# A two-layer macaron network on one core: bulk clears taken out, shared products moved behind the tiles and into the next stage, row scatters and rankings reordered

## The chip, the cores and the metric

The kernel runs on 1 core of one Trainium2 chip. The metric is device time in microseconds from the first to the last instruction of the program and what lies around it; lower is better. Before the change it takes 794.21 us (median of 3 runs, 793.47 to 795.93).

## The reference

Input: 8 sequences of 256 tokens with 256 features, f32, so T = 2048 tokens. Six blocks follow each other, each with a layer norm ahead of it and a residual added behind it. Cut to what matters:

```python
x = x + 0.5 * ffn0(norm(x))     # stage 0: 8 experts, top 2, inner 176; 2 shared experts (352)
x = x + hgrn(norm(x))           # stage 1: gated recurrence along each sequence
x = x + 0.5 * ffn0(norm(x))     # stage 2: the same weights as stage 0
x = x + 0.5 * ffn1(norm(x))     # stage 3: 16 experts, top 2, inner 128; 1 shared expert (128)
x = x + attention(norm(x))      # stage 4
x = x + 0.5 * ffn1(norm(x))     # stage 5: the same weights as stage 3

# ffn, for each token: sigmoid scores, the 2 best experts (with a bias), weights normalised
out = sum_e gate[t, e] * (silu(x @ W1[e]) * (x @ W3[e])) @ W2[e] + shared(x)
shared(x) = (silu(x @ S1) * (x @ S3)) @ S2
```

The order of the six blocks in the kernel is `f0, h, f0, f1, a, f1`.

## The kernel before

**Stages.** `stages` holds the six blocks. Those with experts are called mixtures; `f0` is the wide one (8 experts; 3 chunks of the shared expert's 352 columns, `nk` = 3) and `f1` the narrow one (16 experts, `nk` = 1). So there are two wide stages (0 and 2) and two narrow ones (3 and 5). All five engines have their own queue of instructions, written out by hand in one function each (`sp`, `pool`, `act`, `pe`, `dve`); they wait for each other on counting semaphores. What is late on one engine holds up all that is written behind it.

**Ranking.** A mixture first goes over the tokens in NG = 4 groups of 512. Per group: VectorE takes the new x (`arrive`; in it `combine` adds the results of the stage before, and `shared_add` adds the shared expert's products out of PSUM), ScalarE and VectorE normalise into `XN`, TensorE transposes into `XT` (line 1088), computes the router's logits (1103, 1120), VectorE chooses the two best experts of each token (`choose`), TensorE counts with a triangular matrix how many tokens of the same expert come before (`positions`, lines 1128 and 1131), and VectorE makes a slot number of that (`place`, semaphore `slotted`). Each expert owns a region of SPACE = 2176 rows in a buffer in device memory, `x_rows`.

**Scatters.** GpSimd writes each token's normalised row to its two slots: 8 indirect DMAs of 128 rows per group, 32 per stage (line 664). `in_turn` puts waits ahead of some: in a wide stage, ahead of groups 1 and 2 for the transposed logits two groups on, in group 3 for the ninth shared product (`up` 9) and for the first down product.

**Shared expert.** `shared_up(n)` is one chunk of one group: a gate half (`shared_gate`) and an up half (`shared_rest`), on TensorE (line 1145); ScalarE's SiLU (806) and VectorE's product (2004, `shared_hidden`) follow. A wide stage has 12 of them. 11 (`HELD_UP`) stand between the steps of the ranking and ahead of the tiles, the last behind the tiles. `shared_down(g)` (1173) is the down product of group g, 4 tiles of 3 chunks in a wide stage; groups 0 and 1 stand ahead of the tiles, 2 and 3 behind them.

**Lists and tiles.** `tile_lists` and `copy_lists` (VectorE, and TensorE at 1184) turn the counts into the list of tiles of 128 rows: `FULL` tiles of one expert (28 wide, 24 narrow), and then one tile per expert made of two halves of 64 rows, 36 and 40 tiles in all. SyncE reads starts out of SBUF into registers (line 568) and loads the rows of tile j from `x_rows` (595, halves 599 and 600) into a ring of R = 8 buffers; row j waits until tile j - 8 has been transposed, and every fourth for `dest`, a destination list of VectorE. The transposes of the gathered rows are line 1376 (wide) and 1254 (narrow), the experts' products 1387, 1406, 1416 (wide) and 1302, 1323 (narrow). Results are scattered by GpSimd and loaded back by SyncE (637, 638) for the next stage's `combine`.

**Clears.** The last tile of an expert may read rows that no token wrote, behind the expert's end. Those have to be numbers. In stage 0 SyncE reads the 8 ends into registers and writes 128 rows of zeros behind each (557 to 561). Behind stage 0's tiles it clears all 16 regions for the later stages (639 to 643); GpSimd waits for the lower 8 ahead of stage 2's scatters and for the upper 8 ahead of stage 3's.

## Time and profile before

| | |
|---|---|
| median of 3 runs | 794.21 us (793.47 to 795.93) |
| profiled execution, whole time | 796.67 us |
| its span, first to last instruction | 794.6 us |
| TensorE busy (PE) | 708.9 us, 89% |
| VectorE (DVE), ScalarE (ACT), GpSimd (POOL) busy | 57%, 49%, 37% |
| mean granted TensorE clock | 0.953 of 2.4 GHz |

How to read it: the profile is one execution. Engines are named PE (TensorE), DVE (VectorE), ACT (ScalarE), POOL (GpSimd), and SPq (the queue of SyncE, which issues DMAs). A row gives the start, the time, the engine, the source line and what is written from what; the bracket at its end is the time in which the engine was idle before it, and what ended that. An f32 product shows two instructions for each one in the code, so a whole shared product is x8. The stages lie about here in the span: first wide stage 0 to 174 us, recurrence to 244, second wide stage to 409, first narrow stage to 545, attention to 690 (its end interleaved with the next ranking), last narrow stage to the end. TensorE's granted clock is either 1.2 or 2.4 GHz; the slices of the page give it in tenths:

```profile
PEclk9999999999999998999985999999999998899996
```

### The profile page before, as it was taken

What the parts mean: (1) busy time and instruction counts of PE and PEld (TensorE: products, weight loads), DVE (VectorE), ACT (ScalarE), POOL (GpSimd) and SP (SyncE); (2) the same over time, 40 slices, a digit from 0 to 9 for tenths busy, and PEclk for the clock granted to TensorE, in tenths of its full rate; (3) what the DMA queues carried; (4) which work ended last, traced back from release to release, by engine and by line L of the source; (5) the groups of instructions that cost most, each with busy time, mean ns of one, the idle gap of its engine ahead of it and who ended that gap; (6) DMA issues with size and microseconds to landing.
All of it is one profiled execution on the core that took longest, in us unless ns stands there. A gap on an engine that the chain in (4) does not pass through costs nothing. (4 is left out here: it accounts for less than half of the span.)

```text
span 794.6 us, 14310 instructions
## 1 busy us (share of the span) xinstructions
PE 708.9 (89%) x4174; PEld 459.7 (58%) x4174; DVE 450.1 (57%) x1792; ACT 389.4 (49%) x955; POOL 294.2 (37%) x312
## 2 busy tenths in 40 slices
PE   5998999989999997999977699998899988789991
PEld 3446666464455455666453378656677765468651
DVE  5562333359866561333369743338997866563338
ACT  3831444324545711434246446535788877446530
POOL 0473244412212571343506745550011132655550
PEclk9999999999999998999985999999999998899996
DMA  8944344369999993444287355525000011345529
GB/s 286 327 162 127 91 144 125 101 229 352 351 351 351 352 352 108 122 137 123 86 309 318 130 160 169 159 95 192 1 1 1 1 57 37 116 157 169 155 87 316
DMA packets 102202, 137.19 MB, mean 173 GB/s; under 512 B 12240, under 2 KB 91152, under 8 KB 101520
## 3 DMA queue, kind: packets, MB, share of 16 engines
q1 hardware_dynamic: 88688, 98.52, 39.8%
q0 software_dynamic: 13440, 37.77, 13.2%
q8 instruction: 36, 0.59, 0.3%
q14 instruction: 38, 0.31, 0.1%
HBM read 57.41 MB, written 78.84 MB: 171 GB/s over the span
## 5 line engine op out<-in xcount | busy, mean ns | idle before, releaser
L664 POOL DMA_INDIRECT f_result_rows<-arena x152 | 146.3, 962 | 186.1 <-ACT arena L858 167.0
L664 POOL DMA_INDIRECT slot_rows<-XN,slots x128 | 124.3, 971 | 139.8 <-DVE slots L1861 77.4
L1145 PE MATMUL bank<-XT,f_s 128*128 128x512 f32 (+1 forms) x256 | 124.3, 634 | 0.5 <-DMA f_s<-in_f_s 0.5
L1387 PE MATMUL bank<-w,arena 128*128 (+1 forms) x352 | 97.7, 480 | 0.0
L851 ACT ACTIVATE arena<-bank 128x128 f32<-128x128 f32 (+1 forms) x152 | 45.0, 296 | 98.2 <-PE bank L1387 57.9
L858 ACT ACTIVATE arena<-bank 128x256 f32<-128x256 f32 x152 | 54.5, 383 | 61.4 <-PE bank L1416 46.7
L1302 PE MATMUL bank<-w,arena 128*64 (+1 forms) x448 | 81.9, 386 | 0.1
L1145 PEld LDWEIGHTS bank<-XT,f_s 128*128 128x128 f32 (+1 forms) x256 | 48.5, 198 | 57.4 <-issue 56.6
L1387 PEld LDWEIGHTS bank<-w,arena 128*128 128x128 f32 (+1 forms) x352 | 50.5, 175 | 29.0 <-issue 9.8
L2147 DVE TENSOR_TENSOR arena<-arena,bank 128x176 f32<-128x176 f32 (+2 forms) x108 | 26.6, 274 | 70.2 <-ACT arena L851 69.0
L1302 PEld LDWEIGHTS bank<-w,arena 128*64 128x64 f32 (+1 forms) x448 | 53.0, 161 | 13.9 <-issue 1.6
L1173 PE MATMUL bank<-f_s,arena 128*128 128x256 f32 (+1 forms) x256 | 57.8, 381 | 2.4 <-DVE arena L1949 1.4
L1173 PEld LDWEIGHTS bank<-f_s,arena 128*128 128x128 f32 (+1 forms) x256 | 48.0, 189 | 13.0 <-issue 4.7
L806 ACT ACTIVATE arena<-bank 128x512 f32<-128x512 f32 (+1 forms) x32 | 19.1, 596 | 63.0 <-PE bank L1145 62.8
L2004 DVE TENSOR_TENSOR arena<-arena,bank 128x512 f32<-128x512 f32 (+1 forms) x32 | 21.9, 685 | 46.4 <-ACT arena L806 45.6
L1323 PE MATMUL bank<-w,arena 128*64 (+1 forms) x224 | 45.2, 383 | 2.6 <-DVE arena L2109 2.6
L2156 DVE COPY arena<-bank 128x192 f32<-128x192 f32 x72 | 22.4, 352 | 42.3 <-PE bank L1397 42.3
L744 POOL TENSOR_TENSOR X<-X,a_bo 128x512 f32<-128x512 f32 x8 | 10.1, 1268 | 86.0 <-ACT arena L1001 86.0
L1088 PE MATMUL bank<-ident,XN 128*128 128x128 f32 x192 | 33.3, 295 | 9.4 <-ACT XN L761 5.8
L1406 PE MATMUL bank<-w,arena 128*128 (+2 forms) x176 | 37.6, 384 | 3.2 <-DVE arena L2156 3.2
L1752 DVE BATCH_NORM_STATS2 st<-X 128x6 f32<-128x256 f32 x96 | 34.2, 414 | 5.6 <-DMA X<-in_x 5.0
L779 ACT ACTIVATE XT<-bank 128x512 f32<-128x512 f32 x48 | 27.9, 595 | 18.9 <-PE bank L1088 18.6
(227 smaller groups left out, 1286.3 us busy)
## 6 DMA issues: line engine op xcount, KB each, us to landing
slot_rows<-zeros SPq DMA_DIRECT2D x16, 2312.0 KB, 20.3
arena<-slot_rows SPq DMA_DIRECT2D x104, 136.0 KB, 3.0
XN<-f_result_rows SPq DMA_DIRECT2D x32, 256.0 KB, 5.3
Y<-f_result_rows SPq DMA_DIRECT2D x32, 256.0 KB, 6.1
arena<-slot_rows SPq DMA_DIRECT2D x96, 68.0 KB, 2.5
w<-in_f_w SPq DMA_DIRECT2D x1, 4096.0 KB, 16.7
w<-in_f_w SPq DMA_DIRECT2D x1, 2816.0 KB, 13.9
f_result_rows<-arena POOLq DMA_INDIRECT x152, 2.5
```

The lines of the kernel that those rows point to most:

```text
L664: pool.indirect_dma_start(out=dst, out_offset=bass.IndirectOffsetOnAxis(ap=idx, axis=0), in_=src, in_offset=None).then_inc(done.sem, 16)
L779: act.activation(XT[:, :, at:at + 2 * P], bank[b][:, :].rearrange("p (k n) -> p k n", k=KD), ACT.Copy).then_inc(s["xT"].sem, 1)
L851: act.activation(sg[j % places][:, 0:m.H], of_tile(2, j, m.H), ACT.Silu).then_inc(s["r_silu"].sem, 1)
L858: act.activation(ys[q], of_tile(6, j, D), ACT.Copy).then_inc(s["r_y"].sem, 1)
L1088: last = pe.transpose(bank[b][:, at:at + P], XN[:, GT * g + t, k * P:(k + 1) * P], ident[:, :])
L1145: last = pe.matmul(bank[b + n % 2][0:kp, :], w[:, k, c * P:c * P + kp], XT[:, k, g * GW:(g + 1) * GW], start=(k == 0), stop=(k == KD - 1))
L1173: last = pe.matmul(down_bank(s, g, h)[:, t % 2 * D:(t % 2 + 1) * D], f_HT[0:kp, (g * nk + c) % HTS, t * P:(t + 1) * P], L["s2"][0:kp, c, : ...
L1302: last = pe.matmul(of_tile(2, j, 2 * m.H)[lanes], xsT[j % places][:, k, lanes], L["w13"][:, k, e, :], start=(k == 0), stop=(k == KD - 1))
L1323: last = pe.matmul(of_tile(6, j, D)[lanes], hT[j % places][0:kp, k, lanes], L["w2"][k][:, e, :], start=(k == 0), stop=(k == len(m.KH) - 1))
L1387: last = pe.matmul(of_tile(2, j, 2 * m.H)[lanes], p_xT[p % 2][:, 2 * i + k, lanes], L["w13"][:, k, e, :], start=(k == 0), stop=(k == KD - 1))
L1406: pe.matmul(of_tile(6, j, D)[lanes], p_hT[p % 2][:, c, lanes], L["w2"][0][:, e, :], start=True, stop=False, skip_group_check=True)
L1752: dve.bn_stats(st[:, i, :], X[:, i, :]).then_inc(s["stats"].sem, 1)
```

## The change

It has five parts.

- **Clears.** The bulk clears of all regions, their waits on GpSimd, and the 8 early clears of stage 0 are gone. At the start of the program 128 rows of zeros are written to the first rows of `x_rows`. In each of the four mixtures SyncE now writes 64 rows of zeros behind each expert's end, one such DMA behind the load of each of rows 8 to 15 (wide) or 8 to 23 (narrow); the ends are read four at a time. The wait for these clears (`filled`) stands at row `FULL`, ahead of the halves. The fixed half of a split tile is now the expert's last 64 rows instead of its first ones left (list 2 of `f_start`, read in wide stages too), so that 64 cleared rows do; `moved_past` goes, a few vector operations change.
- **Shared products of stage 2** (`lends`: a wide stage with a narrow one behind it). 9 of 12 up products stand ahead of the tiles instead of 11, 3 behind them. The down product of group 3 is not computed behind the tiles but in stage 3: tile 0 and 1 around the first ranking, 2 and 3 behind the second group's logits. Stage 3's own two shared products stand a little later for it. The product of the last hidden chunk and the shared additions of groups 2 and 3 move on VectorE to stage 3's groups.
- **Scatters of stage 2** don't wait for products any more (`in_turn`).
- **Rankings of stage 2** (`positions`) stand between the two halves of a product instead of behind a whole one.
- **`place` of stage 3's last group** stands ahead of the shared hidden product instead of behind it.

The names of the queues' rows below: `XT,f_s` are shared up products, `f_s,arena` down products, `arena,before` and `arena,ones` the ranking, `ident,XN` the transposes of normalised tokens.

TensorE, second wide stage, from the last group's ranking to the tiles' register read, before:

```order
L1145 MATMUL bank<-XT,f_s 128x512 x4
L1128 MATMUL bank<-arena,before 128x40
L1131 MATMUL bank<-arena,ones 128x32
L1131 MATMUL bank<-arena,ones 128x24
L1131 MATMUL bank<-arena,ones 128x16
L1131 MATMUL bank<-arena,ones 128x8
L1145 MATMUL bank<-XT,f_s 96x512 x4
L1145 MATMUL bank<-XT,f_s 128x512 x4
L1184 MATMUL bank<-arena,ones 128x192
L1173 MATMUL bank<-f_s,arena 128x256 x12
L1145 MATMUL bank<-XT,f_s 128x512 x4
L1173 MATMUL bank<-f_s,arena 128x256 x12
```

The same place on TensorE in the changed kernel:

```order
L1166 MATMUL bank<-XT,f_s 128x512 x4
L1146 MATMUL bank<-arena,before 128x40
L1149 MATMUL bank<-arena,ones 128x32
L1149 MATMUL bank<-arena,ones 128x24
L1149 MATMUL bank<-arena,ones 128x16
L1149 MATMUL bank<-arena,ones 128x8
L1166 MATMUL bank<-XT,f_s 128x512 x4
L1166 MATMUL bank<-XT,f_s 96x512 x4
L1210 MATMUL bank<-arena,ones 128x192
L1184 MATMUL bank<-f_s,arena 128x256 x24
```

The product between the two down products is gone; the other missing one was between the transposes of the second group.

TensorE, start of the first narrow stage, from the transposes of its first group on, before:

```order
L1088 MATMUL bank<-ident,XN 128x128 x8
L1103 MATMUL bank<-XT,f_router 32x128 x8
L1120 MATMUL bank<-ident,arena 128x128
L1128 MATMUL bank<-arena,before 128x80
L1131 MATMUL bank<-arena,ones 128x64
L1131 MATMUL bank<-arena,ones 128x48
L1131 MATMUL bank<-arena,ones 128x32
L1131 MATMUL bank<-arena,ones 128x16
L1088 MATMUL bank<-ident,XN 128x128 x8
```

The same place in the changed kernel, TensorE:

```order
L1106 MATMUL bank<-ident,XN 128x128 x8
L1121 MATMUL bank<-XT,f_router 32x128 x8
L1138 MATMUL bank<-ident,arena 128x128
L1184 MATMUL bank<-f_s,arena 128x256 x3
L1146 MATMUL bank<-arena,before 128x80
L1149 MATMUL bank<-arena,ones 128x64
L1149 MATMUL bank<-arena,ones 128x48
L1149 MATMUL bank<-arena,ones 128x32
L1149 MATMUL bank<-arena,ones 128x16
L1184 MATMUL bank<-f_s,arena 128x256 x3
L1106 MATMUL bank<-ident,XN 128x128 x8
```

Two tiles of the down product (x3 each) of the stage before now stand on both sides of the ranking.

SyncE, last rows ahead of the halves in the narrow stage, before (ISA rows are register arithmetic, TENSOR_LOAD the register reads):

```order
L595 ISA
L595 DMA arena<-slot_rows 128x272
L595 ISA
L595 DMA arena<-slot_rows 128x272
L568 TENSOR_LOAD arena x2
L599 ISA
L599 DMA arena<-slot_rows 64x272
```

The same place in the changed kernel, SyncE; the second of the two TENSOR_LOADs carries the wait for `filled`:

```order
L618 DMA arena<-slot_rows 128x272
L584 ISA
L584 DMA slot_rows<-zeros 64x272
L618 ISA
L618 DMA arena<-slot_rows 128x272
L584 ISA
L584 DMA slot_rows<-zeros 64x272
L591 TENSOR_LOAD arena x2
L621 ISA
L621 DMA arena<-slot_rows 64x272
```

A clear now stands behind each row load there, as behind all from row 8 on.

The diff, cut to its core:

```diff
@@ helpers @@
+        def lends(s):
+            return s is not None and s["kind"] == "f0" and s["next"]["kind"] == "f1"
+        def held_up(s):
+            m = LAYERS[s["kind"]]["m"]
+            return len(m.KS) * (NG - 1) if lends(s) else HELD_UP[len(m.KS)]
+        def ups_behind(s, g):
+            return 2 * g - 1 - (1 if lends(s) and g else 0)
@@ sync @@
             load_x(1)
+            sp.dma_start(x_rows[0:P, :], zeros[:, :]).then_inc(first_rows_zero, 16)
...
-                if s["prev"] is None:
-                    sp.wait_ge(*s["ends"](1))
...
-                    for e in range(E):
-                        sp.dma_start(x_rows[bass.ds(ends[e], P), :], zeros[:, :]).then_inc(s["filled"].sem, 16)
+                def clear_behind(e):
+                    if e % 4 == 0:
+                        load_ends(e, 4)
+                    sp.dma_start(x_rows[bass.ds(ends[e], HALF), :], zeros[0:HALF, :]).then_inc(s["filled"].sem, 16)
...
+                    if j == m.FULL:
+                        sp.wait_ge(*s["filled"](16 * E))
                     if j == 0:
-                        if s["prev"] is None:
-                            sp.wait_ge(*s["filled"](16 * E))
                         sp.wait_ge(*s["rows_out"][0](16 * 2 * GT * (NG - 1)))
-                    if m.FIRST and j == m.FULL:
+                    if j == m.FULL:
                         starts(2, 0, E, 0)
...
                     load_rows(j)
+                    if R <= j < R + E:
+                        clear_behind(j - R)
...
-                if s["prev"] is None:
-                    for e in range(MAXE):
-                        sp.dma_start(x_rows[e * SPACE:(e + 1) * SPACE, :].rearrange("(t p) d -> p t d", p=P),
-                                     zeros[:, :].unsqueeze(1).broadcast_to((P, SPACE // P, ROW))
-                                     ).then_inc(regions_zero[e // MOE0.E], 16)
@@ gpsimd @@
-                    if g in (1, 2) and t == 0:
+                    if g in (1, 2) and t == 0 and not lends(s):
                         pool.wait_ge(*s["lg_psum"](g + 2))
-                    elif g == 3 and t == 0:
+                    elif g == 3 and t == 0 and not lends(s):
                         pool.wait_ge(*s["up"](9))
-                    elif g == 3 and t == 2:
+                    elif g == 3 and t == 2 and not lends(s):
                         pool.wait_ge(*s["down"](GT))
@@ tensor @@
+                    split = lends(s) and g == 1
+                    if split:
+                        shared_gate(g)
+                    elif g and lends(s):
+                        shared_gate(ups_behind(s, g))
+                        positions(s, g - 1)
+                        shared_rest(ups_behind(s, g))
...
+                    if g == 0 and lends(s["prev"]):
+                        lent["hidden"]()
+                        lent["down"](NG - 1, 0)
...
+                        elif lends(s["prev"]):
+                            if g == 1:
+                                lent["down"](NG - 1, 2)
+                                lent["down"](NG - 1, 3)
+                            elif g == 2:
+                                shared_up(0)
+                            elif g:
+                                shared_gate(1)
...
-                for g in range(HELD[s["kind"]], NG):
+                for g in range(HELD[s["kind"]], NG - 1 if lends(s) else NG):
                     shared_down(g)
+                if lends(s):
+                    lent["hidden"] = lambda: pe.wait_ge(*s["hid"](nk * NG))
+                    lent["down"] = shared_down_tile
@@ vector @@
+                if lends(s):
+                    if g >= HELD["f0"]:
+                        shared_add(s, g)
...
-                    if m.FIRST:
-                        dve.tensor_copy(f_start[0:1, 2, 0:E], moved[0:1])
+                    dve.scalar_tensor_tensor(f_start[0:1, 2, 0:E], f_tilf[0:1, 1, 0:E], float(HALF), moved[0:1], ALU.mult, ALU.add)
...
+                    elif lends(s["prev"]):
+                        ahead["lent"](NG * len(MOE0.KS) - 1, NG * len(MOE0.KS))
...
-                            shared_hidden(1, 2)
-                        place(g)
+                            if not lends(s["prev"]):
+                                shared_hidden(1, 2)
+                        place(g)
+                        if g == NG - 1 and lends(s["prev"]):
+                            shared_hidden(1, 2)
```

## Rows read from the trace of the kernel before

**Rows 1.** TensorE by time, second wide stage (start us, us, ..., [idle before <-releaser]).

```profile
290.13 5.46 PE L1173 MATMUL bank<-f_s,arena 128*128 128x256 f32 x24 [0.70 <-DVE arena L1949]
...
295.43 3.60 PE L1145 MATMUL bank<-XT,f_s 128*128 128x512 f32 x8
...
307.64 0.69 PE L1376 MATMUL bank<-ident,arena 64*128 64x64 f32 x8 [3.42 <-DMA arena<-slot_rows]
...
309.79 4.69 PE L1387 MATMUL bank<-w,arena 128*128 x8
...
314.81 2.63 PE L1387 MATMUL bank<-w,arena 128*128 x8
```

**Rows 2.** TensorE in order of time, start of the first narrow stage.

```profile
411.00 1.91 PE L1088 MATMUL bank<-ident,XN 128*128 128x128 f32 x8 [1.92 <-ACT XN L761]
...
418.40 0.25 PE L1128 MATMUL bank<-arena,before 128*128 128x80 f16 x1 [2.58 <-DVE arena L1849]
...
424.19 3.62 PE L1145 MATMUL bank<-XT,f_s 128*128 128x512 f32 x4
```

**Rows 3.** GpSimd in order of time, second wide and first narrow stage.

```profile
262.21 0.96 POOL L664 DMA_INDIRECT slot_rows<-XN,slots  x1 [0.30 <-issue]
...
269.84 0.95 POOL L664 DMA_INDIRECT slot_rows<-XN,slots  x1 [6.67 <-PE bank L1120]
...
299.67 0.96 POOL L664 DMA_INDIRECT slot_rows<-XN,slots  x1 [0.30 <-issue]
...
420.17 0.96 POOL L664 DMA_INDIRECT slot_rows<-XN,slots  x1 [21.94 <-DVE slots L1861]
```

**Rows 4.** VectorE in order of time, the same two stages.

```profile
266.64 0.17 DVE L1861 CAST slots<-arena 128x8 int32<-128x8 f32 x1
...
276.19 0.17 DVE L1861 CAST slots<-arena 128x8 int32<-128x8 f32 x1
...
416.18 0.23 DVE L1837 TENSOR_TENSOR arena<-arena,f_bias 128x64 f32<-128x64 f32 x1 [0.92 <-ACT arena L793]
...
420.07 1.29 DVE L1717 SCALAR_TENSOR_TENSOR X<-bank,X 128x512 f32<-128x512 f32 x2
```

**Rows 5.** SyncE's DMA issues in order of time: start us, us from first to last.

```profile
174.35 109.29 SPq L641 DMA_DIRECT2D slot_rows<-zeros  x16
...
304.63 4.40 SPq L595 DMA_DIRECT2D arena<-slot_rows  x8
...
723.18 0.33 SPq L595 DMA_DIRECT2D arena<-slot_rows  x1
...
728.15 0.48 SPq L599 DMA_DIRECT2D arena<-slot_rows  x1
...
728.83 0.47 SPq L600 DMA_DIRECT2D arena<-slot_rows  x1
```

**Rows 6.** Landing of the scatters (line 664): 240 to 302 us, then 20 to 75 us.

```profile
DMA to landing us min/median/max: 3.5/4.8/6.8
DMA to landing us min/median/max: 2.4/2.4/3.5
```

**Rows 7.** TensorE in order of time, first wide stage.

```profile
13.68 1.22 PE L1145 MATMUL bank<-XT,f_s 128*128 128x512 f32 x1 [0.47 <-DMA f_s<-in_f_s]
...
75.99 3.84 PE L1387 MATMUL bank<-w,arena 128*128 x8
```

**Rows 8.** Lines 561 and 568: ns min/median/max, first, last start us; landing of 561.

```profile
L561 SPq DMA_DIRECT2D slot_rows<-zeros x8: 332/334/568, 54.1 to 58.0; - x8
...
L568 SPq TENSOR_LOAD <-arena x14: 530/968/2037, 58.4 to 724.5; - x14
DMA to landing us min/median/max: 2.0/2.6/4.1
```

**Rows 9.** ScalarE in order of time, the second group's score in the second wide stage.

```profile
259.54 0.20 ACT L793 ACTIVATE arena<-bank 128x32 f32<-128x32 f32 x1 [0.49 <-PE bank L1120]
```

**Rows 10.** TensorE in order of time, ahead of the last stage's first split pair.

```profile
736.61 0.44 PE L1254 MATMUL bank<-ident,arena 128*128 128x128 f32 x2 [0.24 <-DMA arena<-slot_rows]
```

122 lines of the change are left out of this document (66 added, 56 removed).

## The prediction

> **What bounds the kernel now.** I read the page first (busy shares and granted clock by slices: the clock digits fall where a ranking begins or ends), then TensorE in order of time, then the engine on which each TensorE gap ends. TensorE is busy nearly throughout, so a microsecond matters only where it waits, or where work can be moved into such a gap. Two places matter here. Behind the ranking of the second wide stage TensorE has run out of products at 304.2 us and idles 3.42 us for the first gathered rows; its first tile products then take 4.69 us for what takes 2.63 one pair later [rows 1]. In the narrow stage that follows it idles 1.92 us ahead of the first transposes and 2.58 ahead of the first ranking, and products run at 1.2 GHz: half a shared product takes 3.62 us there [rows 2], as long as a whole one, 3.60 us, before [rows 1].
>
> What brings the rows late? GpSimd's scatters run 1.265 us apart (0.96 and a gap of 0.30). The first eight end at 263.2, the next begins at 269.84, released by TensorE's logits; its slots were written at 266.64 already [rows 3, 4]. The last starts at 299.67, and the first row load is issued at 304.63 [rows 3, 5], 4.96 us later. A scatter lands there after 4.8 us in the median, in the first wide stage after 2.4 [rows 6]. What is different is the queue of 16 bulk clears, issued over 109 us from 174.35 on [rows 5].
>
> **The change part by part.** The sum is made against the profiled execution's own time, 796.67 us (span 794.6 and 2.1 around it). The median of the runs shown, 794.21, is 2.46 less; differences are carried over unchanged.
>
> (a) The clear at the start. SyncE issues one more DMA ahead of the router's and the shared weights. The first shared product already waits 0.47 us for those weights [rows 7], so nothing covers it. Eight such issues go out between 54.1 and 58.0 [rows 8], a pitch of 0.56 us, partly beside transfers under way: +0.45, between 0 and +0.9.
>
> (b) Lists. Each wide stage gets one more small vector operation ahead of `experts`, for which TensorE waits 0.70 us [rows 1]. The operations around it take 0.15 to 0.2 us (0.17 for the slots' cast [rows 4]): +0.1 for the first wide stage; in the second, TensorE is not last. The eight early clears of the first wide stage are issued by 58.4 [rows 8], before its last scatters, so taking them away gives nothing. Bounds 0 and +0.3.
>
> (c) Rows of the second wide stage. Three things add up.
> First the ranking. The second group has one product (3.6 us) fewer between its transposes, but ScalarE's chain of table loads takes over: its score waited 0.49 us for TensorE [rows 9], and its second SiLU, gone from this group, frees about as much as one product's wait did, 1.4. So this group gains 1.9 at most, not 3.6. I take 1.6 us, between 0 and 1.9.
> Second the scatters. Slots of group 2 at 266.64 - 1.6 = 265.0, and no wait behind them: the scatter starts at about 265.3, not 269.84. Slots come 9.55 us apart (266.64, 276.19 [rows 4]), eight scatters take 10.1, so the queue stays full and the last starts at 265.3 + 23 x 1.265 = 294.4 instead of 299.67: -5.3.
> Third the landing, 2.4 instead of 4.8 us without the bulk clears: -2.3 or so. The Trainium skill (DMA: Bandwidth & Descriptors, "Latency and other measured facts") gives a memory latency of 0.2 us on average and 2 us at high load; by that the gain would be 1.8, an estimate. The trace's two medians agree in direction and are further apart.
> Row loads then start at 304.63 - 7.5 = 297.1, and the first tile transposes, 3.0 us behind them [rows 1, 5], at 300.2 instead of 307.64: -7.4. Is TensorE free by then? It ends at 304.2 now. The lists come some 1.2 us earlier with the ranking, and the product between the two down halves (3.60 us at 295.43 [rows 1]) is gone: 299.4. Just free. Bounds: -5.0 if the landing does not improve, -8.2 if rows come sooner and TensorE is last.
>
> (d) Clock. With under 1 us of idle instead of 3.42, less of the tiles' start runs at 1.2 GHz. The same eight products take 4.69 us here, 3.84 in the first wide stage, 2.63 at full clock [rows 1, 7]. I take -1.2, between 0 and -2.4 (the products and the transposes beside them at full clock).
>
> (e) Behind the tiles. Two more shared products (7.2 us) and one down product less (5.3) make TensorE 1.9 us longer; it idles 1.92 us there for ScalarE's normalised tiles [rows 2]. Both now arrive together: 0. The moved down product (1.3 us a tile at full clock, 2.6 at 1.2 GHz) goes into the narrow stage: tile 0 in the gap of 2.58 us, tile 1 ahead of the next transposes, tiles 2 and 3 where the half product of 3.62 us stood [rows 2]. VectorE is the limit there. It gets one hidden product (0.69 us) where it idles 0.92, and shared additions, 1.29 for two, one group later, [rows 4]. That shifts the last normalisation by 1.3 us. The rows of the narrow stage, however, hang on GpSimd's queue of scatters, which starts with the first slots, at 420.17 [rows 3], and keeps the shift. +0.3, between -0.3 and +2.5.
>
> (f) Clears behind the ends in the narrow stages. SyncE issues row loads in groups of four, 2.05 us a group (eight in 4.40 [rows 5]), one group in the time of four tiles, 6.5 us. Now 4 clears (a pitch of 0.68 us for a 64-row DMA: 728.15 to 728.83 [rows 5]) and one read of four registers (under the 0.53 of an eight-register read [rows 8], say 0.4) join each: 5.2 of 6.5 us. That fits. But ahead of row 24 stands a new wait for all clears. Row 23 goes out at 723.18 now [rows 5]; three clears and a read later it is 725.6; the last clear goes at 726.1 and lands 2.6 us later [rows 8], 728.7, while one register read of 0.97 us runs; the second, up to 1.3, follows: row 24 at 730.0 instead of 728.15. Rows 25 to 27 queue behind it, and TensorE waits 0.24 us for them already [rows 10]. Some of the 1.9 us is slack that TensorE doesn't see. I take 0.75 a stage, +1.5 for both, between 0 and +4. The skill's same page ("Anatomy of one DMA") puts a fixed 2.0 us on each DMA; by it the wait would end about 0.5 us sooner in each stage, 1 us in all, an estimate. The median of eight such clears is 2.6 here, and that is used. In the wide stages the clears end 12 rows before their wait: 0.
>
> Sum: 0.45 + 0.1 - 7.4 - 1.2 + 0.3 + 1.5 = -6.25. 796.67 - 6.25 = 790.4 for a profiled execution, 788.0 for the median. All low ends together give 783.3, all high ends 796.9; the likeliest case's own range is 784.5 to 790.5.
>
> **Rivals.**
> R1, the clears make rows late. For it: SyncE goes from 2 to 5 of 6.5 us a group, the slowest of the eight clears landed after 4.1 us [rows 8], TensorE has no slack left by row 27 [rows 10]. Against: TensorE waits for no row between 8 and 26 now. With 4.1 instead of 2.6 and no slack at all each stage loses the 1.9 + 1.5 - 0.75 = 2.65 more, of which I count two thirds: 788.0 + 3.5 = 791.5.
> R2, the rows come late all the same, since slots are written behind a hidden product that waits for ScalarE. For it: that is their order in the code, and the second group's chain is ScalarE's [rows 9]. Then the slots of group 2 keep their time, the scatters start at 266.9 and the last at 296.0; with the landing of 4.8 the rows win only 3.7 us, and the clock nothing: 788.0 + 3.7 - 0.3 = 791.4. Against: the landing of 2.4 in the first wide stage.
> R3, the lent products stretch the narrow stage's start at 1.2 GHz: tile 1 costs 2.6 us in a smaller gap and tiles 2 and 3 5.3 where 3.62 stood, so 1.9 + 1.7 less the 1.5 us or so that TensorE is ahead of VectorE: +2.1, 790.1. Against: with its gaps filled the clock may not fall at all.
> R4, slower than before: SyncE's queue becomes the pace of the narrow stages, at rows 8 to 23 of both, 8 groups. It decides once a group of four takes over 6.5 us. With a read as long as the longest here, 2.0 [rows 8], and clears of 0.9 each, a group is 2.05 + 3.6 + 2.0 = 7.65; 8 x 1.15 = 9.2 us, and row 24 another 1 us late in each: 788.0 + 9.2 + 2 = 799.2. Against: even the median read, of up to 16 registers, takes 0.97.
>
> **How the numbers follow.** A measurement of this kernel can tell 0.3%, 2.4 us, from no change: faster means under 791.8. Forecast 0.62, all of it faster. R1 0.13, half of it faster (0.07). R2 0.10, most of it (0.08). R3 0.10, of which 0.05, since other terms can add to it. R4 0.05, slower. Faster 0.62 + 0.07 + 0.08 + 0.05 = 0.82, same 0.13, slower 0.05. The predicted time is the forecast's, 788.0. The range leaves out R4, part of R1 and the forecast's lowest edge: 784.8 to 792.5.
>
> **What would show it.** (c): the second wide stage's scatters unbroken from about 265, the last at about 294.4, landing near 2.4, first tile transposes near 300.2; wrong if after 303. (d): the eight products at the tiles' start in under 4 us. (e): the narrow stage's first transposes some 9 us earlier than 411.0 with no idle before them; idle on VectorE behind tiles 1 to 3 would show R3. (f): the first half-row load 1.9 us later against row 23, and a wait of TensorE for rows ahead of the first split pair of each narrow stage; a wait ahead of earlier transposes is R1 or R4. (a): the first shared product at 14.1 instead of 13.68. The whole is wrong if the first tile transposes of the first narrow stage don't come 7 us or more earlier than now.

## The result and the profile after

Twelve runs of the changed kernel have a median of 792.44 us (788.8 to 797.64), twelve of the kernel before beside them 794.8. The ratio is 0.9964 [0.9946, 0.9982]. Measured once more on another chip it was 0.9983 [0.9965, 1.0002], median 792.49, and with 64 unused bytes added (e11 below) 1.0014 [0.9992, 1.0037]. So the change gains about 0.3%, 2 to 3 us, or less. Forecast were 6.25. The median lies above the 790.5 at which the likeliest case's own range ended and above the 791.8 under which the prediction called a result faster; the wide range (784.8 to 792.5) just holds it.

| | before | after |
|---|---|---|
| profiled execution / span | 796.67 / 794.6 us | 793.31 / 791.3 us |
| TensorE busy, granted clock | 708.9 us, 0.953 | 707.3 us, 0.964 |

**Where it was won.** GpSimd in the second wide stage, after [answers rows 3: the same place as rows 3, in the trace of the changed kernel] (start us, us, engine, line, what, idle before and its releaser):

```profile
263.50 0.96 POOL L684 DMA_INDIRECT slot_rows<-XN,slots  x1 [0.30 <-issue]
266.45 0.96 POOL L684 DMA_INDIRECT slot_rows<-XN,slots  x1 [2.00 <-DVE slots L1917]
...
295.59 0.96 POOL L684 DMA_INDIRECT slot_rows<-XN,slots  x1 [0.30 <-issue]
```

The second group of scatters waits 2.00 us for its slots instead of 6.67 for a product, and nothing interrupts it after that. TensorE there, and in the narrow stage behind it [answers rows 1, 2]:

```profile
289.82 10.66 PE L1184 MATMUL bank<-f_s,arena 128*128 128x256 f32 x48 [0.78 <-DVE arena L2001]
301.27 0.46 PE L1428 MATMUL bank<-ident,arena 64*128 64x64 f32 x8 [0.79 <-DMA arena<-slot_rows]
...
302.96 2.63 PE L1439 MATMUL bank<-w,arena 128*128 x8
...
402.73 1.91 PE L1106 MATMUL bank<-ident,XN 128*128 128x128 f32 x8 [0.80 <-ACT XN L779]
...
407.34 2.77 PE L1184 MATMUL bank<-f_s,arena 128*128 128x256 f32 x6
...
425.83 3.60 PE L1166 MATMUL bank<-XT,f_s 128*128 128x512 f32 x8
...
447.70 0.44 PE L1306 MATMUL bank<-ident,arena 128*128 128x128 f32 x2 [0.61 <-DMA arena<-slot_rows]
```

The first tile transposes come at 301.27 (before 307.64) behind 0.79 us of idle (3.42), and the first eight tile products take 2.63 us (4.69): full clock. The narrow stage begins 8.27 us sooner (402.73, 411.00), and 9.5 us sooner counted from the second wide stage's first transposes, which in this profile come 1.27 us later (245.34, 244.07).

**Where it was given back.** TensorE around the first split pair of the last stage [answers rows 10]:

```profile
728.07 0.44 PE L1306 MATMUL bank<-ident,arena 128*128 128x128 f32 x2 [1.07 <-DMA arena<-slot_rows]
...
733.23 0.44 PE L1306 MATMUL bank<-ident,arena 128*128 128x128 f32 x2 [1.15 <-DMA arena<-slot_rows]
```

These are tiles 24 and 27. Before there was one wait of 0.24 us, at tile 27 [rows 10]. The queue of SyncE ahead of that place [answers rows 5]; L618 is a row load, L584 a clear, L621 and L623 the two halves of a half-row load:

```profile
698.49 0.33 SPq L618 DMA_DIRECT2D arena<-slot_rows  x1
699.34 0.54 SPq L584 DMA_DIRECT2D slot_rows<-zeros  x1
700.07 0.44 SPq L618 DMA_DIRECT2D arena<-slot_rows  x1
...
720.33 0.46 SPq L618 DMA_DIRECT2D arena<-slot_rows  x1
720.98 0.48 SPq L584 DMA_DIRECT2D slot_rows<-zeros  x1
724.94 0.55 SPq L621 DMA_DIRECT2D arena<-slot_rows  x1
725.67 0.51 SPq L623 DMA_DIRECT2D arena<-slot_rows  x1
...
729.63 1.23 SPq L623 DMA_DIRECT2D arena<-slot_rows  x1
731.09 0.47 SPq L621 DMA_DIRECT2D arena<-slot_rows  x1
```

Row 8 before:

```profile
704.50 0.33 SPq L595 DMA_DIRECT2D arena<-slot_rows  x1
```

Row 8 goes out at 698.49, 6.0 us sooner than before, row 23 at 720.33, 2.9 sooner, row 24 at 724.94, 3.2 sooner. What the span had won at row 8 is half gone by row 24. Four rows with their clears and one read take 5.5 to 6.3 us on this queue, where TensorE takes 6.5 for four tiles. What SyncE waited for from 690 us on, before, and from 686 us on, after (us in total, times, longest; the first line is before):

```profile
SPq L593 <- DVE arena L1978: 16.0, 6, 4.4
...
SPq L616 <- DVE arena L2030: 2.0, 1, 2.0
SPq L591 <- DMA slot_rows<-zeros: 0.9, 1, 0.9
```

Before, it came to every fourth row from row 8 to 28 early and waited there for VectorE's list, 2.1 us at row 24. Now it waits so at row 8 alone, and 0.9 us for the last clear: from row 9 on, its own work sets the pace of the row loads.

The table below has the length of each piece in the profiles (e2 and e6 are left out), so that the parts can be told from the run. "Ranking" goes from the second wide stage's first transposes to its first tile transposes; "tiles" from first tile transposes to the first shared product behind them; "narrow start" from that product to the first narrow stage's tiles.

| kernel | ranking | wide tiles | narrow start | narrow tiles | last tiles |
|---|---|---|---|---|---|
| before | 63.6 | 87.4 | 59.9 | 73.0 | 72.7 |
| before again (e8) | 63.9 | 87.5 | 59.8 | 72.8 | 72.5 |
| after | 55.9 | 84.9 | 61.5 | 73.9 | 75.7 |
| after again (e10) | 57.5 | 86.9 | 61.3 | 75.2 | 75.0 |
| after, 64 bytes (e11) | 55.6 | 85.1 | 59.6 | 74.0 | 77.8 |
| own four clears (e1) | 57.5 | 86.6 | 61.3 | 73.8 | 75.3 |
| clears only (e3 / e14) | 61.5 / 61.4 | 86.9 / 86.7 | 59.8 / 60.9 | 75.7 / 75.1 | 75.9 / 75.7 |
| schedule only (e4 / e9) | 73.0 / 62.0 | 86.7 / 87.9 | 60.8 / 59.3 | 72.2 / 72.5 | 72.4 / 72.4 |
| waits kept (e7) | 59.4 | 86.6 | 60.9 | 73.5 | 75.1 |
| not lent (e13) | 55.8 | 85.0 | 64.6 | 77.2 | 76.0 |
| zeros in bulk elsewhere (e5 / e15) | 56.6 / 56.5 | 84.9 / 85.1 | 61.4 / 60.2 | 74.2 / 73.9 | 72.9 / 72.4 |
| the same, 64 bytes (e12 / e16) | 56.3 / 56.6 | 84.9 / 85.1 | 59.6 / 61.6 | 72.5 / 73.5 | 72.7 / 72.8 |

A step of about 1.7 us stands in many cells of one kernel against itself (55.9 and 57.5; 84.9 and 86.9). In both, a stretch of 3.4 us at 1.2 GHz falls into that piece in one run and not in the other. The mean granted clock of the twelve runs goes from 0.962 to 0.971 and their times spread over 9 us; how much of that such stretches make is not shown.

### The profile page after: what moved, and what is told of

Read it like the earlier page. It is cut to its first block and busy times, and to the rows that moved or that the text cites. A ratio compares the mean times of both kernels' runs of the same rounds, so it can differ in the third digit from the quotient of the medians.

```text
span 791.3 us, 14459 instructions
## 1 busy us (share of the span) xinstructions
PE 707.3 (89%) x4174; PEld 457.6 (58%) x4174; DVE 450.9 (57%) x1794; ACT 389.8 (49%) x955; POOL 295.1 (37%) x312
## 5 line engine op out<-in xcount | busy, mean ns | idle before, releaser
L1166 PE MATMUL bank<-XT,f_s 128*128 128x512 f32 (+1 forms) x256 | 121.4, 621 | 0.3 <-DMA f_s<-in_f_s 0.3
L1439 PE MATMUL bank<-w,arena 128*128 (+1 forms) x352 | 96.0, 475 | 0.0
L869 ACT ACTIVATE arena<-bank 128x128 f32<-128x128 f32 (+1 forms) x152 | 45.1, 297 | 95.6 <-PE bank L1439 56.3
L876 ACT ACTIVATE arena<-bank 128x256 f32<-128x256 f32 x152 | 54.5, 383 | 61.6 <-PE bank L1468 46.7
L1184 PE MATMUL bank<-f_s,arena 128*128 128x256 f32 (+1 forms) x256 | 62.3, 401 | 2.1 <-DVE arena L2001 1.6
L1184 PEld LDWEIGHTS bank<-f_s,arena 128*128 128x128 f32 (+1 forms) x256 | 50.8, 202 | 13.2 <-issue 3.8
L762 POOL TENSOR_TENSOR X<-X,a_bo 128x512 f32<-128x512 f32 x8 | 10.2, 1275 | 86.0 <-ACT arena L1019 86.0
L2160 DVE COPY arena<-bank 128x128 f32<-128x128 f32 x44 | 12.8, 291 | 43.7 <-PE bank L1363 38.6
```

What stands on the lines that cost most here:

```text
L869: act.activation(sg[j % places][:, 0:m.H], of_tile(2, j, m.H), ACT.Silu).then_inc(s["r_silu"].sem, 1)
L876: act.activation(ys[q], of_tile(6, j, D), ACT.Copy).then_inc(s["r_y"].sem, 1)
L1166: last = pe.matmul(bank[b + n % 2][0:kp, :], w[:, k, c * P:c * P + kp], XT[:, k, g * GW:(g + 1) * GW], start=(k == 0), stop=(k == KD - 1))
L1184: last = pe.matmul(down_bank(s, g, t // 2)[:, t % 2 * D:(t % 2 + 1) * D], f_HT[0:kp, (g * nk + c) % HTS, t * P:(t + 1) * P], L["s2"][0:kp, ...
L1439: last = pe.matmul(of_tile(2, j, 2 * m.H)[lanes], p_xT[p % 2][:, 2 * i + k, lanes], L["w13"][:, k, e, :], start=(k == 0), stop=(k == KD - 1))
```

## The experiments

Theory Q: the narrow stages lose what SyncE's queue costs (issue time of 16 clears among the row loads, and two list reads ahead of row 24), about 4.5 us in both. Rivals: the wait for the clears alone (W), the transfers (T).

**e1, each half row waits for the clears of its own four experts only.**

```diff
-                    if j == m.FULL:
-                        sp.wait_ge(*s["filled"](16 * E))
+                    if j >= m.FULL and (j - m.FULL) % 4 == 0:
+                        sp.wait_ge(*s["filled"][(j - m.FULL) // 4](64))
```

> The changed kernel, but the clears carry four semaphores and the half rows wait only for the clears of their own four experts; every clear and every list read stays. Theory Q (SyncE's queue is simply full between rows 8 and 24 of a narrow stage: 16 row loads, 16 clears, six register reads): the wait cost only what its landing took, the two list reads still stand behind each other ahead of row 24, so row 24 goes out about 0.9 us sooner in each narrow stage, TensorE's wait there falls from 1.24 to about 0.3, and the kernel gains 1.0 to 1.8 us on the changed one. Rival W (the wait for the last clear is the whole loss): TensorE's waits at rows 24 and 28 both go, the last narrow stage gets 2.5 us shorter and the kernel gains 3.5 to 4 us on the changed one. By neither does anything before the first narrow stage move.

Measured: 0.9968 [0.9943, 0.9993], median 792.92, the same as the changed kernel. TensorE's waits in the last stage:

```profile
726.66 0.44 PE L1306 MATMUL bank<-ident,arena 128*128 128x128 f32 x2 [0.25 <-DMA arena<-slot_rows]
730.56 0.44 PE L1306 MATMUL bank<-ident,arena 128*128 128x128 f32 x2 [0.29 <-DMA arena<-slot_rows]
732.29 0.44 PE L1306 MATMUL bank<-ident,arena 128*128 128x128 f32 x2 [1.29 <-DMA arena<-slot_rows]
```

The wait at row 24 fell to 0.25, as Q said, but the one behind it stayed, and the last tiles still take 75.3 us. W falls: without the wait the half rows queue behind the same 16 clears and reads. The tiles of both narrow stages together gained 0.5 us in its profile (0.4 in the last), less than Q's 1.0.

**e2, the narrow stages' clears by GpSimd**: eight scatters of zeros, `scatter(x_rows, f_clear[:, j - 8:j - 7], zeros[:, :], ...)` ahead of the result scatters of tiles 8 to 15; SyncE issues none there.

> The changed kernel, but in the narrow stages the 16 clears are 8 scatters of zeros (128 rows each) by GpSimd, one ahead of each result scatter from tile 8 to 15, with three more small vector operations for their row numbers; SyncE has only its row loads there. Theory Q (SyncE's issue time): row loads 8 to 23 go out in bursts again as before the change, row 24 about 2.8 us sooner against row 8, TensorE's waits fall to the 0.24 us of before, and the kernel gains 3 to 4.5 us on the changed one, about 788.5. Rival T (the clears cost as transfers, or the length of the second and third tile phase has another cause): under 0.7 us gained. GpSimd is 50% busy in these tiles, a scatter takes 0.96 us; if its result scatters come late the y loads behind the tiles move by up to 1 us, which would show as a longer wait of VectorE for them.

Measured: 1.0286 [1.0249, 1.0323], median 817.38: a miss by 29 us. GpSimd, and what TensorE waits for then:

```profile
725.79 0.96 POOL L687 DMA_INDIRECT f_result_rows<-arena  x1 [0.66 <-ACT arena L884]
727.05 0.96 POOL L687 DMA_INDIRECT slot_rows<-zeros,arena  x1 [0.30 <-issue]
728.31 0.96 POOL L687 DMA_INDIRECT f_result_rows<-arena  x1 [0.30 <-issue]
729.58 0.96 POOL L687 DMA_INDIRECT slot_rows<-zeros,arena  x1 [0.30 <-issue]
...
751.53 0.69 PE L1314 MATMUL bank<-ident,arena 128*128 128x128 f32 x2 [10.95 <-DMA arena<-slot_rows]
```

"50% busy" misled. A scatter occupies the engine for 0.96 of every 1.27 us at best, so one result scatter in 1.625 us leaves 0.36 us, and a clear needs 1.27. The queue got one scatter behind with each clear, and SyncE's wait for the last clear did the rest. Up to row 24, though, TensorE waited as before the change and the row loads went out in bursts again: in the last stage rows 8 to 23 took 18.7 us, as before, against 21.8 in the changed kernel. That is as Q says, but says nothing against T, since only two of the eight scatters of zeros had started when row 23 went out. The total says nothing on Q.

**e5 and e15, zeros in bulk where nothing queues behind them.** Regions 8 to 15 behind the first wide stage (its recurrence follows), regions 0 to 7 behind the first narrow stage (attention follows); clears behind the ends only for eight experts, in the wide stages and every other row of the first narrow one.

```diff
+                if n in (0, 3):
+                    for e in range(MOE0.E, MAXE) if n == 0 else range(MOE0.E):
+                        sp.dma_start(x_rows[e * SPACE:(e + 1) * SPACE, :]...
...
+                    elif m.FIRST and not early(s) and R <= j < R + 2 * MOE0.E and j % 2:
+                        clear_behind((j - R) // 2)
```

> The changed kernel with zeros placed otherwise: regions 8 to 15 in bulk behind the first wide stage's result loads (in the recurrence), regions 0 to 7 in bulk behind the first narrow stage's (in the attention), and clears behind the ends only for 8 experts, in the two wide stages and in the first narrow one (every other row there); the last narrow stage has none and no wait for them. Theory Q (SyncE's issue time costs the narrow stages 3 us at the last one and 0.9 at the first): TensorE's waits at rows 24 and 28 of the last narrow stage fall to the 0.24 us of before, its tiles take 72.7 instead of 75.7 us, and the kernel is 3 to 4 us faster than the changed one, 788 to 789. Rival T (the length of those tiles has another cause): under 0.7 us gained. Rival B (bulk writes beside recurrence or attention cost as much as they save): result loads or products there late by 2 us or more. The high bulk should be through by about 230 us, ahead of the second wide stage's first scatter near 252.

> The kernel of e5 again, beside e16 on one chip. If addresses matter little for it: e15 and e16 within 1 us, both 787 to 790, 4 to 7 us faster than before.

Measured: 0.9945 [0.9921, 0.997] and 0.993 [0.9907, 0.9953], medians 789.77 and 789.09. Both beat the kernel before; against the changed one the medians are 2.7 to 3.4 us lower, but the intervals of their ratios touch. SyncE and TensorE in the last stage of e5:

```profile
683.09 32.34 SPq L619 DMA_DIRECT2D arena<-slot_rows  x24
720.04 0.51 SPq L622 DMA_DIRECT2D arena<-slot_rows  x1
...
728.59 0.44 PE L1318 MATMUL bank<-ident,arena 128*128 128x128 f32 x2 [0.31 <-DMA arena<-slot_rows]
```

The last tiles take 72.9 and 72.4 us, as before the change, against 74.9 to 76.0 in eight profiles with 16 clears there (after, e1, e3, e6, e7, e10, e13, e14; e11, with a stretch at 1.2 GHz in that piece, takes 77.8). With SyncE's clears gone from the last stage and everything else of the change kept, its waits for VectorE's lists are back (1.9 to 4.4 us at rows 12, 16, 20 and 24) and the loss there is gone: it is the clears on SyncE. This run takes away their transfers too, so no run tells Q from T. The trace of the changed kernel does for the most part: row 24 is issued 2.8 us later against row 8, and of this queue's time only 0.9 us is a wait, while a load itself takes hardly longer. The transposes of tile 8 began 2.15 us behind its issue (2.17 before), those of tile 24 2.4 us behind that of its second half (2.2 in e1), with the DMA engines 68% busy from 699 to 725 us (54% from 705 to 728 before). Up to some tenths of a us for T, Q stands. The number of clears shows in the queue as well: from row 8 to row 24 of the first narrow stage it takes 23.6 to 23.9 us in four profiles with no clears, 24.9 to 25.1 in four with 8, 26.0 to 26.9 in nine with 16. Rival B falls: up to the second wide stage e5, e12, e15 and e16 take 240.9 to 243.5 us (244.1 before), and from the first narrow stage's tiles to the last one's 165.7 to 167.4 (166.8 and 167.0 before).

**e3 and e14, the clears alone** (`lends(s)` returns False, so products, scatters' waits and rankings are those of before; e14 also has the unused tile explained at e9).

> The kernel before with only the clears changed: no bulk clears, clears behind the ends in every expert stage; shared products, scatters' waits and rankings as before. Against before: +0.1 at the start, +0.1 lists, rows of the second wide stage sooner by their landing alone. Theory L (the bulk clears doubled the scatters' landing, 4.8 instead of 2.4 us): first tile transposes 2.0 to 2.4 us sooner there, then 3 to 4 us lost in the narrow stages: 1 to 2 us slower than before. Rival (landing does not hang on the bulk clears): the rows gain nothing and it is 3.5 to 4.5 us slower than before.

> The clears-only kernel (e3) with the unused tile of 64 bytes, so at the addresses of before. With e9 (schedule only), e11 (both) and the kernel before it makes a table of four at equal addresses. Theory: rows of the second wide stage 2.1 us sooner by their landing, narrow stages 4 to 5 us longer by SyncE, as in e3, so 2 to 4 us slower than before whatever the addresses. Rival (half of e3's loss was the address): within 1 us of before.

Measured: 1.0059 [1.0038, 1.008] and 1.0055 [1.0035, 1.0075], medians 798.7 and 799.1: 4 to 5 us slower, 2 to 3 more than e3's expectation. The landing came as forecast, 2.4 us in the median:

```profile
DMA to landing us min/median/max: 2.4/2.4/2.9
```

From the last scatter's start to the first tile transposes it is 5.7 us instead of 8.0. This is 2.3 us won; the first narrow stage's tiles lose 2.2 to 2.8, the last one's 3.1 to 3.3. Q's 4.5 us for both was low here (in e14, 1.7 us of each is a stretch at 1.2 GHz).

**e4 and e9, the schedule alone** (bulk clears put back, no clears in the three later stages).

> The changed kernel with the bulk clears put back behind the first wide stage and no clears behind the ends in the other three stages; shared products, scatters and rankings in the new order. Theory L: scatters unbroken from about 266 and the last near 295, but landing near 4.8 us instead of 2.4: first tile transposes of the second wide stage 4 to 5 us sooner than before instead of 7.6 (relative), some of the clock's gain kept; the narrow stages lose nothing. In all 4.5 to 6.5 us faster than before. Rival (bulk clears and dense scatters get in each other's way): scatters more than 1.3 us apart, rows 2 us sooner at most, 2 us faster in all.

Measured: 1.0178 [1.0153, 1.0204], median 806.84. Neither expectation held. The scatters ran unbroken to 293.30, and then:

```profile
173.15 128.17 SPq L667 DMA_DIRECT2D slot_rows<-zeros  x16
305.05 7.71 SPq L619 DMA_DIRECT2D arena<-slot_rows  x4
...
316.13 0.69 PE L1438 MATMUL bank<-ident,arena 64*128 64x64 f32 x8 [17.91 <-DMA arena<-slot_rows]
```

The 16 bulk clears took 128 us to issue instead of 109 [rows 5], from some 20 us in at 310 instead of 350 GB/s; the last landed at 315.3 (the expectation below has 312.9), and row loads on the same queue land behind them: 11.1 us from the first row's issue to its transposes instead of 3.0. What slowed them? The change had removed a small tile (`past_first`, 64 bytes a partition) that stood ahead of `zeros`. In the compiled program the zeros start 224 bytes past a multiple of 256, before 32. e9 puts 64 unused bytes back:

```diff
+        unused64 = sb("unused64", [P, MAXE])
         spare = sb("spare", [P, MOE1.TILES])
```

> The schedule-only kernel with one unused tile of 64 bytes per partition where the kernel before had its `past_first`, so that the zeros and all behind them stand at the addresses of before. Theory A (the source's place decides the speed of the bulk clears): they go at 6.65 us apiece and 350 GB/s again, the last has landed by about 298 instead of 312.9, the rows of the second wide stage no longer queue behind them for 13 us, its first tile transposes come near 301 to 303 instead of 316.1, and the kernel takes 788 to 793 instead of 806.8 us. Rival S (the unbroken scatters slow the bulk clears, or it is the longer list of semaphores): 7.3 us apiece as without the tile, rows near 316, 806.

Measured: 0.9995 [0.997, 1.0019], median 792.91, 14 us faster than e4:

```profile
170.91 113.80 SPq L668 DMA_DIRECT2D slot_rows<-zeros  x16
299.10 4.00 SPq L620 DMA_DIRECT2D arena<-slot_rows  x8
...
303.02 0.69 PE L1439 MATMUL bank<-ident,arena 64*128 64x64 f32 x8 [5.23 <-DMA arena<-slot_rows]
```

350 GB/s again, the last landed at 302.2, 4 us later than the 298 expected. Theory A holds for the bulk clears. The Trainium skill (DMA: Bandwidth & Descriptors, "How a descriptor splits into AXI transactions") says that the first transaction begins at the 256-byte boundary below a descriptor's start and that the bytes before it are fetched for nothing; by it, a row of 1088 bytes costs 35 beats of 32 bytes from offset 32 and 41 from offset 224, 17% more (an estimate). The trace agrees in direction, with 13% (350 to 310 GB/s, 113.8 to 128.2 us), but not for the first 20 us.

e9 also shows why the new schedule needs the clears gone. Even at full speed the bulk clears end at 302.2 (304.0 in the kernel before, just ahead of its first row load at 304.63). SyncE waits for the scatters to land, so that the first row load goes out 6.25 us behind the last scatter's start instead of 2.67, and the tile transposes follow it after 3.92 instead of 3.00: TensorE idles 5.23 us. Alone, the schedule gives nothing (0.9995, with the 64 bytes) and the clears lose 0.6% (0.5% with the 64 bytes, e14). Together they gain 0.3% or 0.2% without the 64 bytes; with them, at the addresses of e9 and e14, the result is 1.0014 (e11), better than the two multiplied (1.005) but not clear of the noise, and not faster than before. That each part helps the other is read from the pieces: the ranking takes 55.6 to 57.5 us with both, 62.0 and 61.4 with one alone.

**e7, GpSimd's four waits for products kept.**

```diff
-                    if g in (1, 2) and t == 0 and not lends(s):
+                    if g in (1, 2) and t == 0:
```

> The changed kernel with the four waits of GpSimd's scatters for TensorE's products put back in the second wide stage; products and clears as changed. If the waits cost what the forecast said: the second eight scatters start behind the logits again, near 268 instead of 264.6, the last scatter 3 to 5 us later, the first tile transposes 3 to 4.5 us later than the changed kernel's, and more of the tiles' start at 1.2 GHz: 3 to 5 us slower than the changed kernel. Rival (the queue was set by the slots, and the earlier rankings alone brought the gain): first tile transposes under 1 us later, same time.

Measured: 1.0029 [1.0002, 1.0055], median 796.59, 4 us slower than the changed kernel. The last scatter starts 53.8 us behind the stage's first transposes: 55.6 before, 50.25 after. So of the 5.35 us the waits gave 3.6 and the rankings 1.8; the rival falls.

**e6 and e13, the last shared down product not lent** to the narrow stage.

```diff
-                for g in range(HELD[s["kind"]], NG - 1 if lends(s) else NG):
+                for g in range(HELD[s["kind"]], NG):
```

> The changed kernel, but the last shared down product of the second wide stage (5.3 us at full clock) and its hidden product stand behind that stage's tiles again instead of in the start of the narrow stage. Theory N (lending costs the narrow start what the forecast's rival R3 said, because half of its products run at 1.2 GHz): TensorE's last down there ends 5.3 us later, first transposes 4 to 5 us later, but the narrow stage's first tile only 0 to 1 us later than with lending, so same within 1 us. Rival G (lending gains what it moves): first tile of the narrow stage 3 us or more later, the kernel 3 us slower than the changed one.

> As e6 (the last shared down product and its hidden product behind the tiles again), without the half product that e6 made twice in the narrow stage. From the start of the last wide up products to the narrow stage's first tile transposes the kernel before takes 59.8 us, the changed one 61.3 to 61.5, e6 64.05. Theory N (the narrow start is bound elsewhere, so lending hides part of a 5.3 us product only): 62.5 to 63.5, that is lending gains 1.2 to 2.2 us of the 5.3, and the kernel is 1 to 2.5 us slower than the changed one. Rival G (lending hides nearly all): 65 or more. Rival R3 (lending gains nothing at 1.2 GHz): 61.5 or less, same as the changed kernel.

e6 made one half product of the narrow stage twice, the first time over the bank that still held the last group's shared sum, so that sum, and with it the output, is another than the reference's, and one half product (2.85 us) too many is in its time: 1.0026 [0.9993, 1.0059]. e13 is without it: 1.0027 [1.0, 1.0054], median 797.17, the narrow start 64.6 us. Against 59.6 to 61.6 with lending, lending hides some 3.7 of 5.3 us. N's 62.5 to 63.5 was too low, G's 65 too high, R3's 61.5 falls. Part of the gain is the clock: in e13 27.3 us of this piece are at 1.2 GHz, in the lending profiles of the changed order 10.2 to 20.5.

**e8, before again**: 796.81 us, one run.

> The kernel before, profiled once more, on the chip of these runs. It tells two things apart. If the bulk clears of the schedule-only kernel were slower (310 GB/s, 7.4 us apiece) because of the chip they ran on, they are slower here too, and the rows of the second wide stage come later than 307.6; if not, they go at 350 GB/s, 6.65 us apiece, as in the first profile. And whether the first clock drop behind the rankings (75.0 us) and the late result load at 172 us stand in every run: if they are a matter of the run, one of them is gone here.

Bulk clears at 6.7 us apiece as in the first profile, so e4's were not slow by the chip. The first clock drop behind the rankings was there again (75.5 us), but not in e1 to e5, e9, e11 and e12: a matter of the run. In all kernels VectorE waits 3.9 to 5.3 us for result loads at 170.

**e10, e11, e12, e16: the addresses for the other kernels.**

> The changed kernel again, beside the other three on one chip, as their measure: 791.5 to 793. Tile phases as in its first profile; whether the clock falls at the start of the first and second wide stage's tiles is a matter of the run (1.6 us each).

> The changed kernel with the unused tile of 64 bytes per partition. Theory A holds for long copies of few, equal descriptors; if it holds for row loads and scatters too (1088 bytes a row), these land sooner, and the kernel gains up to 1 us on the changed one. Rival: no difference beyond 0.7 us, since its queues are bound by issue and not by bytes.

> The kernel with the zeros in bulk beside recurrence and attention, and with the unused tile. Its bulk clears end long before anything waits for them either way, so theory A gives 6.65 instead of 7.3 us apiece and no more than 0.5 us in the whole: 789 to 790, 2 to 3.5 us faster than the changed kernel beside it.

> The kernel of e12 again, beside e15. Theory A2 (64 bytes speed the result loads and weights at the narrow stage's start too): VectorE's wait for result loads there 0.5 to 0.9 instead of 1.2 us, first tile transposes 59.5 instead of 61.3 us behind the last wide up products' start, and 1.5 to 4 us faster than e15. Rival (e12's six runs were lucky ones by the clock): within 1 us of e15.

Measured: e11 1.0014 [0.9992, 1.0037] against e10's 0.9983; e12 0.991 [0.9878, 0.9941] with six runs, but e16, the same program, 0.9941 [0.9916, 0.9966] beside e15's 0.993. So the 64 bytes do nothing measurable there (e12's six runs were lucky ones). Why e11 has a median 2.2 us above e10 is open: its profile shows no piece that is longer but for one stretch at 1.2 GHz in the last tiles, and the profiled execution is the fastest of its twelve (791.19).

## Why the prediction was wrong, step by step

**(c) held.** First tile transposes forecast 7.4 us sooner, measured 7.6 (63.6 to 55.9), 7.0 over nine profiles with the new order and no bulk clears in its way (the changed kernel, e10, e11, e1, e2, e5, e12, e15, e16). Its three terms too: ranking 1.6, measured 1.8; last scatter 5.3, measured 5.35; landing 2.3, measured 2.3 (e3, e7). R2 falls. (Its sum had left out the 1.2 us of (d) that it says are not gained: 792.9, not 791.4.) The Trainium skill's 0.2 and 2 us of memory latency (DMA: Bandwidth & Descriptors, "Latency and other measured facts") gave 1.8; by e3 the rows' medians were nearer.

**(d)** forecast -1.2; measured -2.5 in the first profile, -1.9 over nine. In three of the nine a stretch at 1.2 GHz still falls into the tiles' start, with under 1.6 us of idle ahead of it; never the 6.8 us of before.

**(b)** 1.29 to 1.37 us in the first wide stage between lists and down products: +0.1, as forecast. **(a)** forecast +0.45, measured +0.05: the first shared product came at 13.73. Over all profiles it stands anywhere from 13.4 to 14.8, so the term can't be told from none.

**(e)** forecast +0.3, measured +1.6, over the nine profiles +1.0. TensorE's idle ahead of the first transposes shrank as forecast (1.92 to 0.80), and less of the piece ran at 1.2 GHz (17.1 us instead of 27.3), but from these transposes to the first tiles it then took 1.1 us longer. A wait of VectorE is there that was not before:

```profile
DVE X L1790 <- DMA Y<-f_result_rows: 1.6, 1, 1.6
```

With the down product gone from behind the tiles, the result loads are no longer hidden (0.5 to 1.8 us in every lending kernel, none in before, e3 and e13). That it makes the piece longer was not tested by itself; of the four of the nine profiles with 17.1 us at 1.2 GHz there, the one with a wait of 1.0 us takes 60.2 us, the three with 1.6 to 1.8 take 61.3 to 61.6. I had named ScalarE's tiles as what comes last there and not looked at what VectorE needs ahead of them.

**(f) is the step that failed.** Forecast +1.5 for both narrow stages; measured +1.6 in the first (74.2 us in the mean of the changed kernel, e10, e11 and e1, against 72.6 in four profiles without clears there) and +2.9 in the last (75.4 over the eight profiles named at e5, against 72.6 in eight without), +4.5 in all. "5.2 of 6.5 us. That fits" was short (5.5 to 6.3 measured), and true only as a mean. What it left out is where the slack was. Before, SyncE took 23.65 us from row 8 to row 24 of the last stage, and 13.0 of these were waits for VectorE's lists; clears, their reads and the wait for them put 15.8 us more on the queue, and it took 26.45. From row 9 on it is full. Row 23 went out 7.9 us ahead of its transposes (723.18, 731.11), now 4.9 (720.33, 725.21). So row 24 came 2.8 us later against row 8, in both stages, not 1.9. And the slack hid little of it in the last stage: against tile 8 the transposes of tile 24 came 1.4 us later than before and those of tile 27 2.7 us. Half rows go out 1.3 us apart for tiles of 1.625, so the queue wins back only 0.3 us a tile. I had priced one wait with its landing (0.9 us of waiting; e1 without it: 0.4 us in the last stage) instead of the queue's whole work between rows 8 and 24 (e5: 2.8 us in the last stage), and then taken 0.75 of a range that ended at 4. The sign that I had named, row 24 1.9 us later against row 23, did not come either: it is 4.6 us behind it instead of 5.0, and the delay lies ahead of row 23. The Trainium skill's 2.0 us (DMA: Bandwidth & Descriptors, "Anatomy of one DMA") stand there for DMAs that GpSimd issues; SyncE's last clears landed after 2.5 and 2.8 us in the two narrow stages, near the 2.6 that was used.

R1 gave 791.5, near what was measured, and began with the same count (5 of 6.5 us a group). But its price hung on the last clear landing after 4.1 us (2.5 and 2.8 measured), and its sign, a wait of TensorE at a tile between 9 and 23, did not show: a near hit of the number, not of the mechanism. R4's pace, over 6.5 us a group, wasn't reached. R3's stretch exists, at 1.0 instead of 2.1, and probably from the result loads.

With the measured sizes: 0.1 + 0.1 - 7.0 - 1.9 + 1.0 + 4.5 = -3.2. The two first profiles differ by 3.4 us, the medians of twelve by 2.4. That these are close is in part luck, since the terms are means over different profiles. The two first profiles by themselves differ by +1.3 up to the second wide stage (a stretch at 1.2 GHz from 177.9 us on is 6.8 us long instead of 3.4), then by -7.6, -2.5, +1.6, +0.9 and +3.0 in the columns of the table.

## What to carry to other kernels

A DMA queue that is "80% used" may still be the price: count the slack that its bursts build and who spends it, not only whether the mean fits. Ask of every transfer that is taken off the path what queues behind it, since a better schedule may be worth nothing until another part of the change goes with it. And bulk work belongs where nothing is queued behind it: 16 small clears between row loads cost some 3 us in the last stage, and 37 MB of zeros beside recurrence and attention (e5) cost nothing that shows.

## What the runs showed of the hardware beside that

- Where the source of a bulk copy starts decided its speed: 1088-byte rows of zeros from a partition at 32 bytes past a multiple of 256 went at 350 GB/s, at 224 bytes past it at 310 after the first 20 us or so, in e4, e5 and e15 against before, e8, e9, e12 and e16. Why it starts only then is open. For row loads and scatters no difference showed.
- Scatters of 128 rows landed after 2.4 us in the median without the bulk clears (e3), 4.8 beside them (before), 7.1 beside the slower and longer ones of e4.
- A register read costs by its length: four values 0.30 us (second line), sixteen 0.97 to 1.37 (first line, whose 0.52 is a read of eight):

```profile
L591 SPq TENSOR_LOAD <-arena x16: 522/970/1372, 58.4 to 723.8; - x16
L574 SPq TENSOR_LOAD <-arena x12: 295/302/343, 82.0 to 716.3; - x12
```

- One of the 48 clears of the changed kernel took 1.18 us to issue instead of 0.48, and 5 of its 96 half-row loads 1.19 to 1.65 instead of 0.47.
